# A decoder layer on eight cores: rounded rows transposed as the low f16 halves of their f32 words

**Profiler page.** How to read it: one execution, slowest core, us unless ns; L and a number is a source line. 1 busy time by engine, 2 the same in 40 slices (tenths; PEclk the granted TensorE clock), 3 DMA queues, 4 the chain that set the end, 5 groups by cost and what they waited for, 6 DMA issues and landing times. The chain is left out here.

```text
span 246.1 us, 5052 instructions; the slowest of 8 cores (237.4 to 246.1 us)
## 1 busy us (share of the span) xinstructions
PE 199.1 (81%) x1857; PEld 153.1 (62%) x1857; DVE 180.5 (73%) x509; ACT 131.5 (53%) x275; POOL 99.2 (40%) x135
## 2 busy tenths in 40 slices
PE   7619978999999989679899967954974569769993
PEld 2307867878978887568798856843432357425551
DVE  0455657667989979679595799696547999678974
ACT  2081655767847878775855776301336113717850
POOL 1105552874575575857545110101130304337622
PEclk9956999999999999997999985898699599979999
DMA  5999379975175679793910000000700000000012
GB/s 115 299 267 249 123 151 186 371 258 123 50 233 149 187 219 215 249 244 122 207 24 3 3 1 3 0 2 0 281 1 0 0 0 3 0 0 15 27 47 85
DMA packets 16753, 27.77 MB, mean 113 GB/s; under 512 B 895, under 2 KB 9241, under 8 KB 16601
## 3 DMA queue, kind: packets, MB, share of 16 engines
q1 hardware_dynamic: 16297, 26.79, 38.9%
q10 hardware_dynamic: 432, 0.66, 1.3%
HBM read 26.30 MB, written 1.14 MB: 112 GB/s over the span
## 5 line engine op out<-in xcount | busy, mean ns | idle before, releaser
L529 PE MATMUL g_ps<-kv_s,toep 128*128 128x288 f16 (+3 forms) x128 | 29.4, 245 | 5.4 <-POOL kv_s L415 4.4
L415 POOL TENSOR_TENSOR kv_s<-kv_f,kv_s 128x576 f16<-128x576 f32 x16 | 20.5, 1279 | 29.9 <-ACT kv_s L714 29.9
L699 ACT ACTIVATE prob<-masked,negmax 128x128 f32<-128x128 f32 x64 | 25.6, 449 | 12.4 <-DVE negmax L853 12.2
L530 PE MATMUL g_ps<-kv_s,toep 128*128 128x288 f16 (+3 forms) x128 | 29.0, 246 | 0.0
L1048 POOL TENSOR_TENSOR up<-up,gate 128x512 f32<-128x512 f32 (+1 forms) x12 | 15.3, 1278 | 31.4 <-ACT gate L1259 31.3
L531 PE MATMUL g_ps<-kv_s,toep 128*128 128x288 f16 (+3 forms) x128 | 27.2, 246 | 0.0
L474 PE MATMUL g_ps<-xT,wqkv 128*128 128x256 f16 x64 | 18.7, 292 | 6.8 <-DVE xT L771 6.7
L707 ACT CAST pT_hi<-t_ps 128x384 f16<-128x384 f32 x32 | 15.3, 478 | 15.8 <-PE t_ps L578 15.7
L1143 PE MATMUL gate_ps<-wqkv,xiT 128*128 128x512 bf16 (+1 forms) x48 | 13.0, 398 | 10.4 <-DVE gate L1383 10.3
L853 DVE CUSTOM_DVE_ANT_0 masked<-s_ps,mask_f 128x128 f32<-128x128 f32 x64 | 20.1, 352 | 1.5 <-PE s_ps L568 1.1
L859 DVE TENSOR_TENSOR pT_lo<-t_ps,pT_hi 128x384 f16<-128x384 f32 x32 | 17.7, 554 | 4.6 <-ACT pT_hi L707 4.6
(11 more groups left out here) (213 smaller groups left out, 578.6 us busy)
## 6 DMA issues: line engine op xcount, KB each, us to landing
toep<-taps_split SPq DMA_DIRECT2D x16, 512.0 KB, 6.2
w_rows<-in_w SPq DMA_DIRECT2D x11, 512.0 KB, 4.6
w_rows<-in_w SPq DMA_DIRECT2D x4, 704.0 KB, 15.9
c_in<-in_ctxr SPq DMA_DIRECT2D x4, 384.0 KB, 10.8
s_b<-w_scales SPq DMA_DIRECT2D x1, 1408.0 KB, 6.7
x_sb<-in_x SPq DMA_DIRECT2D x2, 512.0 KB, 10.7
y<-in_wqT SPq DMA_DIRECT2D x1, 1024.0 KB, 11.8
y<-in_wkT SPq DMA_DIRECT2D x1, 1024.0 KB, 14.6
```

The costliest lines, as they stand in the source:

```text
L415: nc.gpsimd.tensor_tensor(low, kv_f[:].rearrange("p n c -> p (n c)"), high, ALU.subtract).then_inc(kv_low, 1)
L529: nc.tensor.matmul(dst, th[:, 0, cols], kv[:, 0, 0:(LT - d) * YW], start=d == 0, stop=False)
L530: nc.tensor.matmul(dst, th[:, 0, cols], kv[:, 1, 0:(LT - d) * YW], start=False, stop=False)
L699: ins = nc.scalar.activation(prob[s % 2][:, at:at + w], masked[s % 2][:, at:at + w], ACT.Exp, bias=negmax[:, s % 2, t:t + 1], scale=-1.0)
```

**Starting point.**

| | before |
|---|---|
| time, median of 3 | 248.17 us (247.07 to 248.5) |
| profiled execution | 247.92 us, span of its slowest core 246.1 us |
| TensorE busy | 199.1 us (81%) |
| VectorE busy | 180.5 us (73%) |
| ScalarE busy | 131.5 us (53%) |
| GpSimd busy | 99.2 us (40%) |
| mean granted TensorE clock, by core | 0.909 to 0.948 |

**Task.**

```python
x = x + attention(layernorm(x), q_w, q_b, k_w, k_b, v_w, v_b, o_w, o_b)
x = x + long_convolution(ctx, ctx, layernorm(x), ssm_kernel, D, 8)

def quant_dequant(v, axis):                 # per row
    scale = max(max(abs(v), axis) / 127, 1e-8)
    return clip(round(v / scale), -127, 127) * scale

xq, w1q, w2q = quant_dequant of layernorm(x), w_gate_up (2816 x 512), w_down (512 x 1408)
gate, up = split(xq @ w1q.T)                # 1408 each
x = x + quant_dequant(silu(gate) * up) @ w2q.T
```

**Patch.** The constant added before the rounding becomes 1.5 * 2^23 + 0x6600. The low 16 bits of the f32 word then read as f16 hold 1536 + integer. The transposes read just these halves (a stride of two f16 elements), with an f16 identity, into the first half of the bank as f16, and the copy out subtracts 1536. The identity kept as bf16 becomes f16, and TensorE waits for it once. The three warming matmuls take a block of `w2T` as stationary operand instead of the identity. The transposes of attention, of the attention output and of the queries stay f32.

```diff
--- before.py
+++ after.py
@@ -40,7 +40,8 @@
 IT = I_FF // P
 N_W1 = 2 * IT
 QMAX, EPS_Q = 127.0, 1e-8
-MAGIC = 1.5 * 2.0 ** 23
+HALF = 1536.0
+ROUND = 1.5 * 2.0 ** 23 + 0x6600
 CH = [(0, 512), (512, 512), (1024, 384)]
 MIX_HEADS = P // HJ
 UNITS = [(2, n, 1) for n in range(DT)] + [(1, n, 2) for n in range(0, N_W1, 2)]
@@ -141,6 +142,11 @@
     return nc.vector.tensor_tensor(at(6, 0, [1, 1]), yy[:, :, 3 * HJ + 5:3 * HJ + 6], q[:, :, 5:6], ALU.mult)
 
 
+def low_halves(t):
+
+    return t.bitcast(F16).rearrange("p (c e) -> p c e", e=2)[:, :, 0]
+
+
 def query_rows(t):
 
     return t.rearrange("p (n h c) -> p h n c", h=MIX_HEADS, c=HJ)
...
@@ -267,6 +273,7 @@
         sem(n) for n in ("st2_done", "mv2_done", "var2_done", "mean2_done", "rstd2_done", "shift2_done", "xq_done", "prod_done",
                          "st3_done"))
     near_done = sem("near_done")
+    eye_copied = sem("eye_copied")
 
     heads = lambda row, g: row.rearrange("p (t j c) -> p t j c", t=DT, j=HPT)[:, g]
     BIASES = [(bv_b[:], bv.broadcast_to([P, D])), (bo_b[:], bo.broadcast_to([P, D]))]
@@ -419,7 +426,7 @@
                 k = UNITS[u][2]
                 pool.wait_ge(winv_done, u + 1)
                 cols, r = unit_columns(u), unit_rows(u).rearrange("p (t d) -> p t d", t=k)
-                nc.gpsimd.tensor_scalar(r[:, 0], r[:, 0], w_inv[:, cols.start:cols.start + 1], MAGIC, ALU.mult, ALU.add).then_inc(rows_scaled, 1)
+                nc.gpsimd.tensor_scalar(r[:, 0], r[:, 0], w_inv[:, cols.start:cols.start + 1], ROUND, ALU.mult, ALU.add).then_inc(rows_scaled, 1)
 
             nc.gpsimd.memset(zeros[:], 0.0).then_inc(zeros_set, 1)
             def query_norm():
@@ -531,13 +538,16 @@
                         mm = nc.tensor.matmul(dst, th[:, 1, cols], kv[:, 0, 0:(LT - d) * YW], start=False, stop=d == LT - 1)
                 if name == "W":
                     u, k = a
+                    if u == 0 and k == 0:
+                        pe.wait_ge(eye_copied, 1)
                     if k == 0:
                         pe.wait_ge(rows_scaled, u + 1)
                     elif u >= DT:
                         pe.wait_ge(rows_scaled_act, u - DT + 1)
                     at, nb = DOWN_SETS[k] if UNITS[u][0] == 2 else (k * DT, DT)
                     for t in range(nb):
-                        mm = nc.tensor.transpose(bank[:, t * P:(t + 1) * P], unit_rows(u)[:, (at + t) * P:(at + t + 1) * P], eye_f)
+                        mm = nc.tensor.transpose(bank[:].bitcast(F16)[:, t * P:(t + 1) * P],
+                                                 low_halves(unit_rows(u)[:, (at + t) * P:(at + t + 1) * P]), eye_h[:])
                 if name == "N":
                     pe.wait_ge(xq_done, a[0] + 1)
                     for t in range(LT):
@@ -655,7 +665,8 @@
                     ins = nc.scalar.copy(y[:, a[0]].rearrange("p l c -> p (l c)"), bank[:, 0:LT * YW])
                 if name == "W":
                     nb = DOWN_SETS[a[1]][1] if UNITS[a[0]][0] == 2 else DT
-                    ins = nc.scalar.activation(unit_target(*a), by_tile[:, 0:nb], ACT.Copy, bias=-MAGIC)
+                    turned = bank[:].bitcast(F16)[:, 0:nb * P].rearrange("p (t c) -> p t c", t=nb)
+                    ins = nc.scalar.activation(unit_target(*a), turned, ACT.Copy, bias=-HALF)
                 if name == "N":
 
                     act.wait_ge(kv_made, (3 + a[0]) * CTX_HEADS // CHUNK)
@@ -689,7 +700,7 @@
                 at = unit_columns(u).start + 1
                 act.wait_ge(winv_done, u + 1)
                 r = unit_rows(u)[:, D:2 * D]
-                nc.scalar.activation(r, r, ACT.Copy, bias=MAGIC, scale=w_inv[:, at:at + 1]).then_inc(rows_scaled_act, 1)
+                nc.scalar.activation(r, r, ACT.Copy, bias=ROUND, scale=w_inv[:, at:at + 1]).then_inc(rows_scaled_act, 1)
 
             def exps(s):
                 act.wait_ge(max_done, s + 1)
@@ -732,7 +743,7 @@
                     normalise(1)
                     pairs_high(0)
                 take(n)
-            nc.scalar.copy(eye_b[:], eye_f)
+            nc.scalar.copy(eye_h[:], eye_f).then_inc(eye_copied, 1)
             for s in range(LAST_STEP):
                 for job in TAKEN_EARLY[s]:
                     take(NUMBER[job])
@@ -785,7 +796,8 @@
                     ins = nc.vector.scalar_tensor_tensor(out=r, in0=bank[:, 0:width], scalar=1.0 / UP, in1=r, op0=ALU.mult, op1=ALU.add)
                 if name == "W":
                     nb = DOWN_SETS[a[1]][1] if UNITS[a[0]][0] == 2 else DT
-                    ins = nc.vector.tensor_scalar(unit_target(*a), by_tile[:, 0:nb], MAGIC, None, ALU.subtract)
+                    turned = bank[:].bitcast(F16)[:, 0:nb * P].rearrange("p (t c) -> p t c", t=nb)
+                    ins = nc.vector.tensor_scalar(unit_target(*a), turned, HALF, None, ALU.subtract)
                 if name == "M":
                     ins = nc.vector.tensor_tensor(x_sb[:, a[0]], bank[:], x_sb[:, a[0]], ALU.add)
                 ins.then_inc(bank_free[n % G], 1)
...
@@ -1124,7 +1136,7 @@
                 else:
                     pe.wait_ge(xiT_done, r)
                 for t in range(DT):
-                    mm = nc.tensor.transpose(t_ps[:, t * P:(t + 1) * P], x_c[r][:, t * P:(t + 1) * P], eye_f)
+                    mm = nc.tensor.transpose(t_ps[:].bitcast(F16)[:, t * P:(t + 1) * P], low_halves(x_c[r][:, t * P:(t + 1) * P]), eye_h[:])
                 mm.then_inc(xi_full, 1)
 
             def gate_up(r, c):
@@ -1151,7 +1163,8 @@
                     hidden_transposed(pe, k - 2)
                 at, w = CH[c]
                 for i in range(w // P):
-                    mm = nc.tensor.transpose(h_ps[k % 2][:, i * P:(i + 1) * P], hid_t[:, at + i * P:at + (i + 1) * P], eye_f)
+                    mm = nc.tensor.transpose(h_ps[k % 2][:].bitcast(F16)[:, i * P:(i + 1) * P],
+                                             low_halves(hid_t[:, at + i * P:at + (i + 1) * P]), eye_h[:])
                 mm.then_inc(hi_full, 1)
 
             def project_down(r, c):
@@ -1170,7 +1183,7 @@
             def spin(n, bank):
 
                 for _ in range(n):
-                    nc.tensor.matmul(bank[:], eye_b[:], w2T[:, 0, :], start=True, stop=True)
+                    nc.tensor.matmul(bank[:], w2T[:, 0, 0:P], w2T[:, 0, :], start=True, stop=True)
 
             attended(0)
             attended(1)
@@ -1246,11 +1259,11 @@
 
             def round_tokens(r):
                 act.wait_ge(xmul_done, r + 1)
-                nc.scalar.activation(x_c[r][:], x_c[r][:], ACT.Copy, bias=MAGIC, scale=x_mul[:, r:r + 1]).then_inc(xt_done, 1)
+                nc.scalar.activation(x_c[r][:], x_c[r][:], ACT.Copy, bias=ROUND, scale=x_mul[:, r:r + 1]).then_inc(xt_done, 1)
 
             def tokens_out(r):
                 act.wait_ge(xi_full, r + 1)
-                nc.scalar.activation(xiT[r][:], t_ps[:].rearrange("p (t c) -> p t c", t=DT), ACT.Copy, bias=-MAGIC).then_inc(xiT_done, 1)
+                nc.scalar.activation(xiT[r][:], t_ps[:].bitcast(F16)[:, 0:D].rearrange("p (t c) -> p t c", t=DT), ACT.Copy, bias=-HALF).then_inc(xiT_done, 1)
 
             def silus(r, c):
                 at, w = CH[c]
@@ -1265,7 +1278,7 @@
                     act.wait_ge(shi_done, r + 1)
                 if r > 0:
                     act.wait_ge(hi_full, piece(r - 1, c) + 1)
-                nc.scalar.activation(hid_t[:, at:at + w], up[r % 2][:, at:at + w], ACT.Copy, bias=MAGIC, scale=sh_inv[:, r:r + 1]).then_inc(ht_done, 1)
+                nc.scalar.activation(hid_t[:, at:at + w], up[r % 2][:, at:at + w], ACT.Copy, bias=ROUND, scale=sh_inv[:, r:r + 1]).then_inc(ht_done, 1)
 
             def hidden_out(r, c):
                 at, w = CH[c]
@@ -1273,8 +1286,8 @@
                 act.wait_ge(hi_full, k + 1)
                 if r >= 2:
                     act.wait_ge(d_full, r - 1)
-                nc.scalar.activation(hiT[r % 2][:, at // P:(at + w) // P, :], h_ps[k % 2][:, 0:w].rearrange("p (t c) -> p t c", c=P),
-                                     ACT.Copy, bias=-MAGIC).then_inc(hiT_done, 1)
+                nc.scalar.activation(hiT[r % 2][:, at // P:(at + w) // P, :], h_ps[k % 2][:].bitcast(F16)[:, 0:w].rearrange("p (t c) -> p t c", c=P),
+                                     ACT.Copy, bias=-HALF).then_inc(hiT_done, 1)
 
             center(0)
             attended_high(0)
@@ -1412,8 +1425,8 @@
                 k = piece(r, c)
                 dve.wait_ge(hi_full, k + 1)
                 dve.wait_ge(d_full, r - 1)
-                nc.vector.tensor_scalar(hiT[r % 2][:, at // P:(at + w) // P, :], h_ps[k % 2][:, 0:w].rearrange("p (t c) -> p t c", c=P),
-                                        MAGIC, None, ALU.subtract).then_inc(hiT_done_dve, 1)
+                nc.vector.tensor_scalar(hiT[r % 2][:, at // P:(at + w) // P, :], h_ps[k % 2][:].bitcast(F16)[:, 0:w].rearrange("p (t c) -> p t c", c=P),
+                                        HALF, None, ALU.subtract).then_inc(hiT_done_dve, 1)
 
             def down_scaled(r):
```

(8 more changed lines are left out.)

**After the run.** New time over old: 0.9675, so faster.

The changed kernel took 239.93 us against 248.33 us before, the medians of four executions each. The ratio is 0.9675, 95% interval 0.9634 to 0.9716: 3.2% or 8.1 us faster. In a second comparison, made later, it took 240.75 against 247.89 us, ratio 0.9710 (0.9657 to 0.9763), or 7.2 us. The forecast was 243.2 us. One disturbed execution of each kernel (256.7 and 249.41 us) stands in the first two medians and is left out of the ratio.

The account below looks back on a forecast made before the run. TensorE was taken as close to the limit while weights are turned, VectorE right behind; in the second half they take turns on the chain. 248.2 - 3.2 (first half) - 1.8 (second half) = 243.2 us, range 239.8 to 247.6 us.

Parts of the forecast that it names:

- A transpose costs TensorE half: Every turned tile on TensorE: f16 transposes start about 0.06 us apart instead of 0.116, so each costs 0.055 us less.
- The milder rival: TensorE's strided stationary read sets the 0.11 us per transpose; time stays near 248 us (within 0.5%: chance 0.10).
- The narrower transposes bring about 5 us: Whole kernel: cheaper TensorE transposes save 3.2 us in the first half and 1.8 us in the second.
- the first half's share: 132 weight transposes save TensorE 7.3 us, of which 3.2 us reach the end.
- somewhat under half: Part of TensorE's 7.3 us on weight transposes expected to reach the end, 3.2 us, as VectorE has little free time.
- Its evictions from the banks need not become shorter: VectorE's copies of turned tiles out of PSUM may stay at about 0.68 us for 512 columns; no gain counted.
- VectorE as the second limit: While weights are turned, VectorE is right behind TensorE, with 1.7 of 20 us free, limiting the first half's gain.
- The second half, 1.8 us: 25 hidden-row and 12 token transposes on the chain save 2.0 us, nearly all real: 1.8 us.
- The clock as a way to lose: TensorE drops to its lower clock earlier; 20 us more at 0.74 costs about 6 us, giving 249.5 (slower: chance 0.08).

**Why the prediction was right in its direction and short in its sum.**

The main cause of the 7 to 8 us is two shorter costs of a turned tile, one on TensorE and one on VectorE. With only the transposes narrower (VectorE's evictions held at 0.68 us) the kernel took 243.07 us against 248.61, ratio 0.9802; with only the evictions shorter (each f16 transpose issued twice) 245.21 us, ratio 0.9881; with both put back 248.50 us, ratio 0.9987. The forecast, 243.2 us, counted the first cost and put the second at nothing.

- **A transpose costs TensorE half: right.** It was to cost 0.055 us less, from the distance of f16 matmuls. Measured: starts 0.057 us apart where they were 0.116, and on the chain 0.22 us for four where it was 0.44. The milder rival, that the strided reading of the stationary tile holds the old distance, is out by the same 0.057 us; the load of that tile takes 99 ns, as the contiguous f16 load of the convolution does (101 ns), against 144 ns for f32. The Trainium skill, TensorE: Matmul & The Clock Gate, section on weight-path perf modes, says that the fast weight load needs 128 columns of a type other than FP32 and allows a step between columns of up to 1,024 elements, so a step of two would not stop it; the 99 ns agree with it.
- **The narrower transposes bring about 5 us: right in the sum, the first half's share too large.** The forecast gave 3.2 us to the first half and 1.8 to the second. Transposes alone measured 4.9 us (3.4 to 6.5 by the interval). Of 192 x 0.055 = 10.6 us that TensorE saves, about half reaches the end. But the stretch in which the weights are turned became only 2.1 us shorter by them, where 3.2 were forecast as "somewhat under half" of 7.3 us, an estimate made from VectorE's 1.7 us of free time in 20. So the sum fits better than its parts, which is in part luck. In the last 30 us they brought 1.4 us, from 30.3 us to 28.9; 25 hidden-row and 4 token transposes stand on the chain there, which by 0.055 us each makes 1.6 us.
- **"Its evictions from the banks need not become shorter": wrong, and the step that failed.** The term was left at zero. VectorE's copy of 512 columns from PSUM fell from 0.681 to 0.413 us when its source became f16, 5.6 us of VectorE in all; that alone is worth 3.0 us, nearly the gap between 5.0 us forecast and 8.1 measured. A column more cost 1.05 ns from f32 and 0.48 ns from f16, by copies of 384 and 512 columns, so the price of a column about halved; with a second tensor input the f16 copy took 680 ns again. The Trainium skill, VectorE: DVE Perf Modes, section on why PSUM operands drop a tier, says that an operand in PSUM caps an operation at twice the rate, and at single rate for fp32. The trace agrees: f32 took 681 ns, f16 413 ns, and a column from f16 cost about half of one from f32.
- **VectorE as the second limit: right as a reading, and it should have led to the eviction.** The forecast took only a part of TensorE's 7.3 us, as VectorE was busy 18.34 of 20 us where TensorE was fullest. With the old evictions the stretch of the weight transposes indeed shortened by 2.1 us only, with the new ones by 4.0 (from 90.8 us).
- **The second half, 1.8 us: too small.** Changing it alone gave 3.2 us (244.81 against 247.89 us). The interval, 2.1 to 4.3 us, leaves out 1.8. By the traces 1.8 to 1.9 us of the gain lie behind the first hidden-row transpose, where the stretch went from 30.3 to 28.4 us at an equal granted clock of 0.94. How the rest splits was not isolated; there the granted clock differs from core to core.
- **The clock as a way to lose: seen, but small.** The forecast feared 6 us for one more stretch of 20 us at a lower clock. The granted clock from 140 to 160 us was 0.74 before and 0.76 after, so that stretch did not come. But the mean over the eight cores fell from 0.930 to 0.920 in the profiled executions, and a part of that fall lies where the weights are turned: 0.98 on seven of eight cores with the change, 1.00 on six of eight before it, and 1.00 on all eight with the short evictions and every f16 transpose issued twice. The one core of the changed kernel that kept 1.00 there was 0.2 to 0.5 us quicker (86.5 us against 86.7 to 87.0).

**What to carry to other kernels.**

When a change alters the type of a tile that passes through PSUM, price the reader as well as the writer: here the copy out on VectorE was worth 3.0 us beside 4.9 us of transposes, and VectorE was already the next limit before the change, busy 18.34 of the 20 us in which TensorE was fullest. An integer from a rounding constant can be placed so that the low half of the f32 word is a valid f16; both engines then handle 16 bits, and no extra conversion is needed. When cores differ in granted clock, compare a stretch only among cores at the same clock: here the mean over all eight cores showed 1.4 us for the time from the first hidden-row transpose to the end, where cores at the same clock showed 1.8. Two costs can be put back one at a time and together; that the pair returns to a ratio of 0.9987 is what makes the split trustworthy.

**What the runs showed of the hardware that was not expected.**

- VectorE's one-tensor copy of 128x512 to bf16 takes 0.413 us from f16 in PSUM and 0.681 us from f32; with a second tensor input (f32 zeros in SBUF) 0.680 us from the same f16.
- ScalarE's copy of 128x512 takes 596 ns from either type. From f16 VectorE is now 0.18 us quicker at it; whether moving an eviction there pays was not tried, and VectorE is the fuller of the two (175.1 us busy against 131.4 after the change).
- A stationary tile read with a step of two f16 elements loads in 99 ns, a contiguous one in 101 ns.
- In the kernel before, the last stretch (first hidden-row transpose to last sum) took 28.7 us on two cores with a granted clock of 1.00 and 30.3 to 30.4 us on six with 0.94.
